# A graph network on one core: SyncE gathers 20 of 1290 tiles row by row, ACT issues the stores of the adjacency counts

### What is the reference?

```python
for l in range(2):                                   # relational layers
    W = einsum('rb,bio->rio', coeff[l], basis[l])    # 8 relations, 256 x 256
    all_h = einsum('ni,rio->rno', h, W)
    msg = all_h[etype, src] * norm                   # 82500 edges, dst sorted
    h = segment_sum(msg, dst, 2500) + bias[l]        # relu after the first
...
for l in range(3):                                   # mean layers: agg = A @ h / deg
    agg = segment_sum(h[src], dst, n) / deg
```

### Which lines change?

Ten tiles of each layer (tiles 80, 138, ... 602) leave the ring of POOL. Their rows are fetched by SyncE with 128 separate DMAs of 1 KB each, at an address read from a register, into one of two slots laid over the first 512 columns of `ei`, 2 x 10 x 128 = 2560 DMAs in all. The 128 DMAs of a tile are spread over the 58 steps that end 12 tiles before it is summed; eight row numbers are loaded into registers at a time. The row numbers come in as a new input and are scaled to byte offsets by DVE once. ACT, behind its cast, loads the row base, waits for the previous store of the counts to land, and issues the next; SyncE no longer does.

```diff
+ROW_TILES = [80 + 58 * j for j in range(10)]
+ROW_LEAD = 12
...
+def row_plan():
+    plan = {}
+    for j, tile in enumerate(ROW_TILES):
+        lo, hi = (ROW_TILES[j - 1] - ROW_LEAD if j else 2), tile - ROW_LEAD
+        for r in range(128):
+            plan.setdefault(lo + r * (hi - lo) // 128, []).append((j, r))
+    return plan
...
+POOLED = [n for n in range(2 * T) if n % T not in ROW_TILES]
+PLACE = {n: p for p, n in enumerate(POOLED)}
...
         def pool_fast(e):
-            for n in range(FIRST, 2 * T):
-                if n >= NG:
-                    e.wait_ge(s_sum, n - NG + 1)
+            for p in range(FIRST, len(POOLED)):
+                n = POOLED[p]
+                e.wait_ge(s_sum, POOLED[p - NG] + 1)
...
         def act_counts(e, a):
             w, i = divmod(a, TA)
             if i < TA - 1:
                 return
+            if w == 0:
+                e.wait_ge(s_prep, 40)
+            r = row_base(e, ba2i[0:1, w:w + 1], 8 * (N - 1))
             if w >= 4:
                 e.wait_ge(s_ad, 16 * (w - 3))
             e.wait_ge(s_cnt, a + 1)
             e.copy(Aw8[:, w % 4, :], bank[6 + w % 2][:, 0:NB]).then_inc(s_aw8, 1)
+            if w > 0:
+                e.wait_ge(s_ad, 16 * w)
+            e.wait_ge(s_aw8, w + 1)
+            e.dma_start(Adw[bass.ds(r, 128), :], Aw8[:, w % 4, :]).then_inc(s_ad, 16)
...
         def pe_sums_of(e, l, t):
...
+                    if n in PLACE:
+                        rows = G[0:k, PLACE[n] % NG, c * 128:(c + 1) * 128]
+                        if c == 0:
+                            e.wait_ge(s_land[PLACE[n] % NG], 16 * (PLACE[n] // NG + 1))
+                    else:
+                        q = row_number(l, n - l * T)
+                        rows = GS[:, q % 2, c * 128:(c + 1) * 128]
+                        if c == 0:
+                            e.wait_ge(s_row[q % 2], 16 * 128 * (q // 2 + 1))
...
+        def sp_rows(e, l, t):
+            table = bytes_of(x if l == 0 else H1)
+            for j, r in ROWS.get(t, []):
+                q = l * len(ROW_TILES) + j
+                if l == 0 and j + r == 0:
+                    e.wait_ge(s_at, 1)
+                if l == 1 and j + r == 0:
+                    e.wait_ge(s_h1, 16 * NW)
+                if r == 0 and q > 1:
+                    e.wait_ge(s_sum, (q - 2) // len(ROW_TILES) * T + ROW_TILES[(q - 2) % len(ROW_TILES)] + 1)
+                if r % 8 == 0:
+                    half, at = divmod(j * 128 + r, len(ROW_TILES) * 64)
+                    _, regs[:] = nc.values_load_multi_w_load_instructions(
+                        di[32 * half:32 * half + 1, at:at + 8], engines=[mybir.EngineType.SP], min_val=0, max_val=(N - 1) * 4 * D,
+                        skip_runtime_bounds_check_because="indices are numbers of rows of the table")
+                e.dma_start(GS8[r:r + 1, q % 2, :], table[0:1, bass.ds(regs[r % 8], 4 * D)]).then_inc(s_row[q % 2], 16)
...
         def sp_layer(e, l):
+            if l == 0:
+                sp_indices(e)
             for t in range(T + (TAIL if l == 0 else 2)):
                 n = l * T + t
+                sp_rows(e, l, t)
...
-                if t < T:
-                    for a in COUNTS.get(n, []):
-                        sp_counts(e, a)
```

More of the change, by code:

```diff
@@ L92 @@
 LASTG = len(GROUPS) - 1
+ROWS = row_plan()
+POOLED = [n for n in range(2 * T) if n % T not in ROW_TILES]
+PLACE = {n: p for p, n in enumerate(POOLED)}
 NU = 2 * NC * LASTG
@@ L143, in take, with program @@
     e.sem_clear(sem)
-def program(nc, x, ramp, ramp_col, srcT, dstT, etT, wT, large, small, basis, coeff, bias, W_in, b_in, W_agg, W_self,
+def program(nc, x, ramp, ramp_col, src_rows, srcT, dstT, etT, wT, large, small, basis, coeff, bias, W_in, b_in, W_agg, W_self,
             b_rows, W_out, b_out, out):
@@ L218, in program @@
         hT = sb("hT", [128, 2, N], F32)
+        GS = ei[:, 0:512].bitcast(F32).rearrange("p (s f) -> p s f", f=256)
+        GS8 = ei[:, 0:512].bitcast(U8).rearrange("p (s f) -> p s f", f=4 * D)
         mask = sb("mask", [128, NW], F32)
@@ L260, in program @@
         s_land = [sem(f"s_land{i}") for i in range(NG)]
+        s_ix, s_at, s_row = sem("s_ix"), sem("s_at"), [sem("s_row0"), sem("s_row1")]
         s_sel, s_sum = sem("s_sel"), sem("s_sum")
@@ L317, in rows_of @@
         def rows_of(e, n, table):
-            t = n % T
+            t, slot = n % T, PLACE[n] % NG
             k = edge_rows(t)
-            e.indirect_dma_start(G[0:k, n % NG, :], None, table, bass.IndirectOffsetOnAxis(ap=si[0:k, t:t + 1], axis=0)).then_inc(
-                s_land[n % NG], 16)
+            e.indirect_dma_start(G[0:k, slot, :], None, table, bass.IndirectOffsetOnAxis(ap=si[0:k, t:t + 1], axis=0)).then_inc(
+                s_land[slot], 16)
         def pool_setup(e):
@@ L399, in dve_bases @@
             e.memset(mask[:, NW - 1:NW], 1.0).then_inc(s_mask, 1)
+            e.wait_ge(s_ix, 32)
+            at = di[0:33, 0:len(ROW_TILES) * 64]
+            e.tensor_scalar(at, at, 4 * D, None, ALU.mult).then_inc(s_at, 1)
         def pool_fast(e):
-            for n in range(FIRST, 2 * T):
-                if n >= NG:
-                    e.wait_ge(s_sum, n - NG + 1)
+            for p in range(FIRST, len(POOLED)):
+                n = POOLED[p]
+                e.wait_ge(s_sum, POOLED[p - NG] + 1)
                 if n == T:
@@ L911, in pe_degree, with row_number @@
             e.matmul(bank[6 + c % 2][:, 0:CH], Mr[0:PB, 0, :], Dr[0:PB, b % 5, :], start=(j == 0), stop=(j == JB - 1)).then_inc(s_dpe, 1)
+        def row_number(l, t):
+            return l * len(ROW_TILES) + ROW_TILES.index(t)
         def pe_sums_of(e, l, t):
@@ L923, in pe_sums_of @@
                     n, k = l * T + t - TA + 1 + i, edge_rows(t - TA + 1 + i)
-                    if c == 0:
-                        e.wait_ge(s_land[n % NG], 16 * (n // NG + 1))
-                    mm = e.matmul(bank[2 + wg % 3][:, c * 128:(c + 1) * 128], G[0:k, n % NG, c * 128:(c + 1) * 128],
+                    if n in PLACE:
[7 more added lines that the diff above has]
+                            e.wait_ge(s_row[q % 2], 16 * 128 * (q // 2 + 1))
+                    mm = e.matmul(bank[2 + wg % 3][:, c * 128:(c + 1) * 128], rows,
                                   S[0:k, n % NSS, :], start=(i == 0), stop=(i == TA - 1))
@@ L965, in sp_store @@
             e.dma_start(dst[bass.ds(r, 128), :], src_).then_inc(s_stored, 16)
[L967 to L975, removed]
         def sp_load_x(e, g):
@@ L983, in sp_load_x, with sp_indices, bytes_of @@
             e.dma_start(xw[:, g % 2, :], x[bass.ds(r, 128), :]).then_inc(s_xw[g % 2], 16)
+        def sp_indices(e):
+            e.dma_start(di[0:1, 0:len(ROW_TILES) * 64], src_rows[0:1, :]).then_inc(s_ix, 16)
+            e.dma_start(di[32:33, 0:len(ROW_TILES) * 64], src_rows[1:2, :]).then_inc(s_ix, 16)
+        def bytes_of(table):
+            return table.bitcast(U8).rearrange("(o n) f -> o (n f)", o=1)
+        def sp_rows(e, l, t):
[14 more added lines that the diff above has]
+                e.dma_start(GS8[r:r + 1, q % 2, :], table[0:1, bass.ds(regs[r % 8], 4 * D)]).then_inc(s_row[q % 2], 16)
+        regs = []
         def sp_layer(e, l):
+            if l == 0:
+                sp_indices(e)
             for t in range(T + (TAIL if l == 0 else 2)):
                 n = l * T + t
+                sp_rows(e, l, t)
                 for g, k in STEPS[l].get(t, []):
@@ L1691, in _ @@
                 sp_layer(e, 0)
-                for a in COUNTS["between"]:
-                    sp_counts(e, a)
                 for g in range(2):
@@ L1718 @@
         "ramp_col": np.arange(128, dtype=np.float32).reshape(128, 1),
+        "src_rows": np.ascontiguousarray(np.concatenate([np.asarray(src).reshape(-1)[128 * t:128 * (t + 1)] for t in ROW_TILES])
+                                         .reshape(2, len(ROW_TILES) * 64)),
         "srcT": tiles(src, 0),
@@ L1740 @@
     o = nc.dram_tensor("out", (N, D), mb.dt.float32, kind="ExternalOutput").ap()
-    program(nc, h["x"], h["ramp"], h["ramp_col"], h["srcT"], h["dstT"], h["etT"], h["wT"], h["large"], h["small"], h["basis"], h["coeff"], h["bias"],
+    program(nc, h["x"], h["ramp"], h["ramp_col"], h["src_rows"], h["srcT"], h["dstT"], h["etT"], h["wT"], h["large"], h["small"], h["basis"], h["coeff"], h["bias"],
             h["W_in"], h["b_cols"], h["W_agg"], h["W_self"], h["b_rows"], h["W_out"], h["b_out"], o)
```

### What does the profiler show before the change?

One profiled execution on the slowest core, in us unless ns is written; L12 is line 12 of the kernel. 1 busy time (PEld: TensorE's weight loads), 2 busy tenths in 40 slices (PEclk: granted clock), 3 DMA queues, 4 the chain that ended last, 5 costly groups with the idle time before them and its releaser, 6 DMA issues.

```text
span 2265.8 us, 32084 instructions
## 1 busy us (share of the span) xinstructions
PE 1748.3 (77%) x9593; PEld 1453.5 (64%) x9593; DVE 1149.3 (51%) x4021; ACT 477.1 (21%) x1011; POOL 1240.8 (55%) x1302
## 2 busy tenths in 40 slices
PE   5777677767667667757788787787887898899998
PEld 3655566556555555646676666666766776777776
DVE  7657754444444444525465555655444454432345
ACT  2001111111111111101212221222244411343322
POOL 6666666666666666456666666666666656200000
PEclk9779889898988988977899989989989899999999
DMA  7333333333333333223333433333444433130011
GB/s 231 95 91 99 101 99 98 100 100 98 99 101 99 98 101 99 79 83 109 107 108 106 115 105 104 112 108 106 130 131 136 128 91 110 40 96 13 1 37 47
DMA packets 144349, 221.63 MB, mean 98 GB/s; under 512 B 79230, under 2 KB 99598, under 8 KB 144174
## 3 DMA queue, kind: packets, MB, share of 16 engines
q0 software_dynamic: 62016, 169.04, 26.0%
q1 hardware_dynamic: 77166, 45.62, 7.0%
q10 hardware_dynamic: 4992, 4.88, 0.7%
HBM read 202.30 MB, written 17.13 MB: 97 GB/s over the span
## 4 chain that ended last, share of the span: by engine, by line
PE 65%; issue 12%; another core or an unknown queue 10%; DVE 8%; ACT 3%; DVEq 1%; DMA 1%; POOL 0%; ACTq 0%; SPq 0%; POOLq 0%
PE bank L926 26%; PE bank L794 13%; PE bank L1125 8%; PE bank L777 4%; PE bank L844 3%; DVE RY L588 2%; PE bank L1091 2%; PE bank L1135 1%; PE bank L776 1%; PE bank L823 1%; DVE RY L577 1%; DVE RY L464 1%; ACT RY L638 1%; PE bank L911 1%
## 5 line engine op out<-in xcount | busy, mean ns | idle before, releaser
L926 PE MATMUL bank<-RY 128*128 128x128 f32 x5160 | 789.6, 306 | 117.5 <-issue 100.5
L926 PEld LDWEIGHTS bank<-RY 128*128 128x128 f32 x5160 | 750.4, 220 | 169.0 <-issue 133.2
L320 POOL DMA_INDIRECT RY<-H,si x645 | 616.6, 956 | 376.0 <-issue 154.3
L320 POOL DMA_INDIRECT RY<-in_x,si x645 | 619.5, 960 | 328.8 <-issue 160.1
L588 DVE TENSOR_SCALAR RY<-iot,c,wgt 128x128 f32<-128x128 f32 x1290 | 457.4, 359 | 638.9 <-PE bank L926 340.0
L777 PE MATMUL bank<-RY 128*128 128x320 bf16 x645 | 201.0, 335 | 119.0 <-issue 65.7
L647 ACT CAST RY<-bank 128x320 uint8<-128x320 f32 x215 | 91.5, 426 | 928.6 <-remote 522.2
L794 PE MATMUL bank<-RX,RY 128*128 128x256 f32 x704 | 203.5, 413 | 52.8 <-issue 44.9
L577 DVE TENSOR_TENSOR RY<-RY,bank 128x256 f32 x430 | 178.5, 415 | 68.4 <-PE bank L926 36.3
L1125 PE MATMUL bank<-Ar,hs 125*128 125x500 f32 x800 | 204.2, 405 | 0.0
L464 DVE TENSOR_SCALAR RY<-iotN,bcol 128x320 bf16<-128x320 f16 x645 | 196.8, 305 | 0.0
(11 more groups left out here) (130 smaller groups left out, 1227.8 us busy)
## 6 DMA issues: line engine op xcount, KB each, us to landing
RY<-in_x,si POOLq DMA_INDIRECT x645
RY<-H,si POOLq DMA_INDIRECT x645
Ad<-RY SPq DMA_DIRECT2D x215, 40.0 KB
A<-Ad SPq DMA_DIRECT2D x22, 312.5 KB
D<-Ad SPq DMA_DIRECT2D x20, 305.2 KB
RX<-in_basis ACTq DMA_DIRECT2D x2, 2048.0 KB
AhG<-Ad SPq DMA_DIRECT2D x6, 610.4 KB
H<-RY SPq DMA_DIRECT2D x22, 128.0 KB
```

The source lines that it names most:

```text
L320: e.indirect_dma_start(G[0:k, n % NG, :], None, table, bass.IndirectOffsetOnAxis(ap=si[0:k, t:t + 1], axis=0)).then_inc(s_land[n % NG], 16)
L926: mm = e.matmul(bank[2 + wg % 3][:, c * 128:(c + 1) * 128], G[0:k, n % NG, c * 128:(c + 1) * 128], S[0:k, n % NSS, :], start=(i == 0), sto ...
```

### What were the times without the change?

| what | before |
| --- | --- |
| median of 3 runs | 2269.45 us |
| the profiled execution | 2267.58 us, its span 2265.8 us |
| PE busy / POOL busy | 1748.3 us (77%) / 1240.8 us (55%) |
| DVE busy / ACT busy | 1149.3 us (51%) / 477.1 us (21%) |
| gathers on the software queue (q0) | 169.04 MB, 26.0% of the 16 DMA engines |
| first and last gather of layer 1 begin at | 5.0 us, 947.7 us |
| first and last gather of layer 2 begin at | 976.7 us, 1940.4 us |
| mean granted TensorE clock | 0.895 |

### What happened to the run time?

Slower: a run takes 3.9% more time than it did.

The change makes the kernel slower: 2358.03 us (median of 9 runs, 2351.87 to 2371.34) against 2269.71 us of the kernel before, measured beside it (10 runs), ratio 1.0392 with a 95% interval of 1.0371 to 1.0413. That is 88 us, outside the forecast range of 2238 to 2282 us and on the other side of "no change".

What follows compares the result with a forecast made beforehand. The prediction took the loop of gather, landing and sum in the relational layers as the bound: 2269 us, less 19 for 20 gathers removed, plus 2 for ACT's stores, SyncE's rows at nothing, gives 2252 us, range 2238 to 2282 us.

Steps and rivals of the forecast that it cites:

- 20 gathers out of POOL's loop: Relational layers: 20 of 1290 gathers leave POOL's loop, at least 25 us and at most 29 us, taken as 19 us less.
- the stores on ACT: ACT's queue, busy for 21%: about 1 us of loading and issuing per store, 215 times, 2 us counted as reaching PE.
- the price of a row DMA: SyncE's queue: DMAs back to back start 0.51 us apart, address work on top; 0.66 us available for each, so it keeps up.
- 12 tiles of lead: SyncE's row fetches end 12 tiles before the sum; this lead of 18 us was to cover SyncE's waits.
- the loop of gather, landing and sum: Two relational layers: POOL waits for ring slots that PE frees after gathers land; taken as the bound, 1.46 to 1.49 us per tile.
- POOL's own floor: POOL: a gather occupies 0.96 us plus the usual 0.30 us between two, 1.26 us, the least each removed gather gives back.
- the whole pace of 1.47 us: Relational layers: the most each removed gather gives back, 29 us in all, if the loop is the bound throughout.
- The cut to two thirds: Gain from 20 gathers cut to 19 us, as nothing is gained where PE, DVE or a layer's end sets the pace.
- The way to the other side: SyncE: a row costs 0.70 us, 2560 take 1792 us, PE waits for each of 20 tiles; about 2300 us; slower had 0.24.

### Why was the prediction wrong?

The sum was 2269 - 19 + 2 = 2252 us; the measured time is 2358 us, 88 us above before. Taken from the runs, as differences of their times (the last line is what remains, and the four add up to the 88 us):

| term | forecast | measured |
| --- | --- | --- |
| 20 gathers out of POOL's loop, with the stores on ACT | -19 + 2 us | -25.4 us |
| DVE's wait for the row numbers at the start | not in the sum | +11.9 us |
| SyncE issuing 128 and not 64 rows per tile | 0 | +73 us |
| what fetching 64 rows per tile costs beyond the first two terms | 0 | +28 us |

**The main cause is that SyncE cannot keep the pace, and PE waits for its rows.** The step that failed is the price of a row DMA, and with it the wait of PE for rows, which the sum had at nothing: the prediction took 0.51 us, read from two DMAs of weights issued back to back near the start, added address work, and let SyncE keep up "narrowly" with 0.66 us, the 85 us of 58 tiles divided by 128. In the changed kernel's first layer a row costs 0.706 us (265 rows in 187.2 us with the stores between them), 128 rows take 90.4 us, and PE's waits for row tiles, 58 tiles apart, end 91.2 us apart. PE waits on those rows 76.2 us in 8 waits, and from 250 to 960 us the chain of waits that ended last holds SyncE's instructions and the gaps between them, with no work of PE. With SyncE fetching 64 of the 128 rows of each tile the kernel took 2283.4 us, and with all 128 rows but only every 80th tile, which leaves 0.92 us per row, 2288.5 us; in neither does PE wait for rows any more. The slip from 0.66 to 0.71 us is small, but nothing absorbs it: 12 tiles of lead are eaten once, and from the third row tile on PE waits each time. From first to last gather the first layer took 1002.4 us, and 949.5 us with 64 rows per tile: 53 us, or 6.6 us for each of the eight waits.

**Why a row costs more than its instructions.** A row DMA with its move begins 0.32 us after the one before, and eight with their register load take 3.4 us, 0.43 us per row, as long as nothing is gathered: 66 rows took 28.6 us with the gathers left out. Amid gathers single steps of SyncE take 0.70 us, and nine rows from 621.06 us on took 6.23 us. The chain of waits of the changed kernel shows it between 621 and 628 us (start us, duration us, what), where there is no PE in the chain at all:

```profile
622.28 0.69 issue
...
623.01 0.69 issue
...
623.74 0.69 SPq L1040
...
624.45 0.69 SPq L1040
```

and 20 us earlier, while POOL stood still for 7.40 us and the DMA engines were busy for 8%, the same instructions ran free:

```profile
600.57 0.23 SPq L1040
...
600.89 0.23 SPq L1040
...
601.21 0.23 SPq L1040
```

That gathers cause it is shown by leaving them out, in one run; whether by their issue on POOL or by their traffic (the DMA engines were busy for 6% without them, 33% with them), and by which path, was not tried. A hint stood in the trace before: of the DMAs of weights on the same queue, the prediction used the two at 20.35 and 20.86 us, while those from 21.89 us on came 1.3 to 1.4 us apart with durations up to 1.61 us:

```profile
23.20 0.70 SPq L302 DMA_DIRECT2D wts<-in_W_agg  x1
24.60 1.03 SPq L302 DMA_DIRECT2D wts<-in_W_self  x1
25.99 1.61 SPq L302 DMA_DIRECT2D wts<-in_W_out  x1
```

Those carry 256 KB each, so they do not price a row, but they show that two close neighbours are no price for 2560 DMAs. POOL issued a gather every 1.3 us beside the close ones too, so a gather in flight does not slow the queue at every moment; what changed at 22 us stays open. The Trainium skill (DMA: Bandwidth & Descriptors, section Issuing engines are not separate DMA queues) says that issuing from several engines only saves sequencer time, "which is usually small relative to the DMA itself". Measured by the time of the DMA engines, the trace does not agree for rows of 1 KB: a row took SyncE's queue 0.32 us at best and 0.71 us in the first layer. Its two packets took the DMA engines some 0.1 us or less together, an estimate from the two hardware queues, whose packets took 7.7% of the time of 16 engines before and 7.9% after, with 5124 packets more. How long a row takes to land no run here shows.

**What held.** The prediction read the loop of gather, landing and sum as the bound of the layers, and the runs bear that out: with neither POOL nor SyncE fetching the 20 tiles, and ACT issuing the stores, the kernel took 2243.1 us, 25.4 us less (21.6 to 29.0). That is 1.27 us per gather (1.08 to 1.45), which agrees with the 1.26 us that it gave as POOL's own floor and does not exclude the whole pace of 1.47 us. The cut to two thirds was not needed. With all gathers but the first 16 left out the kernel took 1737.7 us, although PE waited for SyncE's rows there too (63.2 us in the first layer). The stores on ACT were priced at 2 us; alone they gave 2270.9 us against 2268.5 us, no difference that can be measured. The way to the other side that the prediction named, a row at 0.70 us and PE waiting for the row tiles, is what happened in the first layer, in eight of ten tiles; it was given 2300 us, 58 us too little, and all of "slower" had a chance of 0.24.

**What the prediction did not see.** DVE, before its first selection matrix, waits in order for the row numbers, which SyncE loads behind the weights and biases: 13.8 us in the changed kernel. With that load and wait alone added to the kernel before it took 2280.4 us, 11.9 us more. And with 64 rows per tile, where PE waits for none of them, 2283.4 us is 28 us above what the saved gathers and the late start give (2268.5 - 25.4 + 11.9 = 2255.0 us). With every 80th tile the same reckoning leaves 25 us. It does not grow with the number of DMAs (1280 and 1792); whether it goes with that of tiles (20 and 14) the spread of the runs does not tell. It is a slightly slower pace in both layers: from first to last gather the two layers took 949.5 and 967.1 us with 64 rows per tile, and 928.5 and 949.5 us with the 20 tiles fetched by nobody. That is 21.0 and 17.6 us more, with the late start within the first. Why the pace is slower stays open.

In the second layer the loss was 27 us and the explicit waits on rows are few (7.2 us in 3). There SyncE has other loads between the rows, and the chain of waits still runs through its queue: 26.5% of the layer at the row DMA and 29.1% "issue", where SyncE's queue has 0% of the whole chain of the kernel with 64 rows per tile. Some of PE's waits for what hangs on those loads are longer (26.5 us against 7.8 us for one of ACT's steps), another is shorter (5.8 us against 50.7 us), so the waits alone do not give the loss. This is read from the traces and was not isolated.

### What carries over to other kernels?

Work that is moved to an idle queue has to be priced per instruction, amid the traffic it will run in, and compared with the pace it must hold: a queue that is 6% too slow (90.4 us where 85 us were to be had) and on which the others wait in order sets the time of the whole stage, and a lead only delays that. Take the price from the distance between starts over a long run of such instructions on that queue, not from two close neighbours or from a median duration: here the median was 225 ns with gathers and 228 ns without, and the row cost 0.71 and 0.43 us. And look where the helpers of a change (an index load, a scaling) stand in the order of each engine, as 16 us at the very start cost 12 us here.

### What did the runs show of the hardware?

SyncE's queue is slowed while POOL's indirect DMAs run: in the first layer a row cost it 0.43 us without gathers and 0.60 to 0.74 us amid them. A register move took 29 to 38 ns with no gather about and up to 777 ns amid gathers, and a row DMA 224 to 285 ns against up to 729 ns. The load of eight registers did not show it in its median (783 and 690 ns), and in the second layer one row DMA took 1491 ns without gathers too. ACT's queue did not show it in the changed kernel, in the same stretches (its store of the counts, min/median/max ns):

```profile
L677 ACTq DMA_DIRECT2D Ad<-RY x215: 337/343/377, 170.7 to 1677.0; - x108
```

Whether that is because of the engine or because ACT issues one DMA in 7.0 us (215 from 170.7 to 1677.0 us) was not tried; SyncE issued the same stores at nearly the same rate in the kernel before, and there its share of them reached 1396 ns.

Each row DMA adds two packets: the two hardware queues carried 51330 + 35952 = 87282 packets after and 77166 + 4992 = 82158 before, 5124 more, 2 x 2560 for the rows and 4 for the two index loads; with 64 rows per tile it was 84722, which is 2 x 1280 + 4 more than before. By the Trainium skill (DMA: Bandwidth & Descriptors, section Why a DMA increments its semaphore by 16 and not by 1) the last descriptor of each DMA engine that takes part is the write to the semaphore. The trace agrees with that if each row runs on one DMA engine: one packet of data and one for the semaphore.
